# Attention layer of a four-layer graph network: the exponentials are also written to PSUM, and the product with the values reads them there

### Which function is being tuned?

```python
def _L0_gnn_ref(embeds, qW, kW, vW, rows, cols):
    q = (embeds[rows] @ qW).reshape(e, HEADS, dh)
    k = (embeds[cols] @ kW).reshape(e, HEADS, dh)
    v = (embeds[cols] @ vW).reshape(e, HEADS, dh)
    scores = jnp.clip(jnp.einsum('ehd,ehd->eh', q, k), -10.0, 10.0)
    exp_s = jnp.exp(scores)
    norms = jax.ops.segment_sum(exp_s, rows, num_segments=nvar)[rows]
    w = exp_s / (norms + 1e-08)
    res = jax.ops.segment_sum(w[:, :, None] * v, rows, num_segments=nvar).reshape(nvar, d)
    return embeds + res
...
x = _layernorm(x + _L0_gnn_ref(x, L0_gnn_qW, L0_gnn_kW, L0_gnn_vW, src, dst), axis=-1)
```

### What does the change do?

ScalarE takes the exponential twice: first into columns 384 to 399 of the chunk's PSUM bank `Q`, which the queries (columns 0 to 383) leave free, with the signal `a_exp`; then into `pay` in SBUF as before, with a new signal `a_den`. VectorE's product of the values reads the weights from the PSUM copy and waits for the first of the two. The transposes of `pay`, and the next use of `score`, wait for the second.

```diff
--- before.py
+++ after.py
@@ -795,7 +795,10 @@
             s_st = [ph.sem(f"st{u}") for u in range(U)]
             v_pick, v_prod, v_red, v_clip, v_pay, v_scan = (ph.sem("v_" + n) for n in ("pick", "prod", "red", "clip", "pay", "scan"))
             t_q, t_z, t_fwd, t_back = (ph.sem("t_" + n) for n in ("q", "z", "fwd", "back"))
-            a_exp, a_msg, a_out = (ph.sem("a_" + n) for n in ("exp", "msg", "out"))
+            a_exp, a_den, a_msg, a_out = (ph.sem("a_" + n) for n in ("exp", "den", "msg", "out"))
+
+            def weight(s):
+                return Q[s][:, K * D:K * PAY].rearrange("p (k h) -> p k h", k=K)
             rel_c = rel_row.rearrange("(c e) -> c e", e=CH)
             keep_c = keep0_row.rearrange("(c e) -> c e", e=CH)
             out_c = scan_out0.rearrange("(c p k) d -> c p (k d)", p=P, k=K)
@@ -857,6 +860,7 @@
                         after(e, v_scan, c - 1)
                         e.matmul(Z[c % 2][0:PAY, :], ones_b[:, 0:PAY], keep[c % U][:, :], start=True, stop=True).then_inc(t_z, 1)
                         e.wait_ge(v_pay, c + 1)
+                        e.wait_ge(a_den, c + 1)
                         after(e, a_msg, c - 1)
                         for k in range(K):
                             ins = e.transpose(M[c % 2][0:PAY, k * P:(k + 1) * P], pay[c % 2][:, k, :], ident[:, :])
@@ -895,7 +899,7 @@
                         e.tensor_tensor(prod[:, :, :], Q[s][:, 0:K * D].rearrange("p (k d) -> p k d", k=K), got[c % U][:, :, 0:D],
                                         ALU.mult).then_inc(v_prod, 1)
                         e.wait_ge(v_prod, c + 1)
-                        after(e, a_exp, c - 1)
+                        after(e, a_den, c - 1)
                         e.tensor_reduce(score[s][:, :, :], prod[:, :, :].rearrange("p k (h d) -> p k h d", h=HEADS), AX_X, ALU.add).then_inc(v_red, 1)
                         e.wait_ge(v_red, c + 1)
                         e.scalar_tensor_tensor(score[s][:, :, :], score[s][:, :, :], -10.0,
@@ -908,7 +912,7 @@
                         e.wait_ge(a_exp, c + 1)
                         e.tensor_tensor(pay[s][:, :, 0:D].rearrange("p k (h d) -> p k h d", h=HEADS),
                                         got[c % U][:, :, D:2 * D].rearrange("p k (h d) -> p k h d", h=HEADS),
-                                        pay[s][:, :, D:PAY].unsqueeze(3).to_broadcast([P, K, HEADS, DH]), ALU.mult).then_inc(v_pay, 1)
+                                        weight(s).unsqueeze(3).to_broadcast([P, K, HEADS, DH]), ALU.mult).then_inc(v_pay, 1)
                     scan(NCH0 - 1)
 
                 @block.scalar
@@ -931,7 +935,9 @@
                         s = c % 2
                         e.wait_ge(v_clip, c + 1)
                         after(e, t_fwd, c - 1)
-                        e.activation(pay[s][:, :, D:PAY], score[s][:, :, :], ACT.Exp).then_inc(a_exp, 1)
+                        after(e, v_pay, c - 1)
+                        e.activation(weight(s), score[s][:, :, :], ACT.Exp).then_inc(a_exp, 1)
+                        e.activation(pay[s][:, :, D:PAY], score[s][:, :, :], ACT.Exp).then_inc(a_den, 1)
                         e.wait_ge(t_fwd, c + 1)
                         after(e, v_scan, c - 1)
                         e.activation(msg[s][:, :], M[s][0:PAY, :], ACT.Copy).then_inc(a_msg, 1)
```

### What did one profiled run look like?

How to read it: one execution, slowest core, us unless ns; L and a number is a source line. 1 busy time by engine, 2 the same in 40 slices (tenths; PEclk the granted TensorE clock), 3 DMA queues, 4 the chain that set the end, 5 groups by cost and what they waited for, 6 DMA issues and landing times. The chain is left out here.

```text
span 12153.8 us, 129981 instructions
## 1 busy us (share of the span) xinstructions
PE 8667.7 (71%) x34411; PEld 6504.9 (54%) x34411; DVE 5721.3 (47%) x10781; ACT 2670.7 (22%) x5194; POOL 8498.6 (70%) x8582
## 2 busy tenths in 40 slices
PE   2136666666499999978999999799999925444542
PEld 2125555555366666646666666666666613333331
DVE  4975555555533333324333333333333345555555
ACT  0002222222122222222222222122222213333332
POOL 1047777777777777765777777677777757777776
PEclk9997555555555555555555555555555555555555
DMA  3036666666433333322333333233333313333332
GB/s 100 0 106 159 159 159 158 159 159 159 123 92 93 93 93 93 93 67 69 93 93 93 93 93 92 76 93 93 93 93 93 92 44 82 82 82 81 81 82 48
DMA packets 1017000, 1189.05 MB, mean 98 GB/s; under 512 B 481524, under 2 KB 834195, under 8 KB 1015919
## 3 DMA queue, kind: packets, MB, share of 16 engines
q0 software_dynamic: 305536, 521.41, 18.5%
q1 hardware_dynamic: 637239, 599.52, 15.2%
q10 hardware_dynamic: 73504, 59.80, 1.9%
HBM read 751.68 MB, written 428.15 MB: 97 GB/s over the span
## 5 line engine op out<-in xcount | busy, mean ns | idle before, releaser
L833 POOL DMA_INDIRECT e_got<-kv_tab,dst_cols x1664 | 1928.4, 1159 | 512.8 <-issue 512.5
L1058 POOL DMA_INDIRECT e2a_got<-x_tab,e2a_idx x1616 | 1525.0, 944 | 616.2 <-issue 492.2
L1686 POOL DMA_INDIRECT e_got<-h_tab,e_idx x1616 | 1527.1, 945 | 537.0 <-issue 452.2
L1058 POOL DMA_INDIRECT e2b_got<-x_tab,e2b_idx x1616 | 1525.1, 944 | 508.4 <-issue 492.2
L1058 POOL DMA_INDIRECT e_got<-x_tab,e_idx x1616 | 1524.8, 944 | 506.4 <-issue 492.2
L862 PE MATMUL e_M<-ident,e_pay 128*100 128x128 f32 x1664 | 440.8, 418 | 784.6 <-DVE e_pay L909 783.7
L1078 PE MATMUL e_EA<-we_We,e_attr 33*128 33x96 f32 x3232 | 880.2, 450 | 87.8 <-DMA e_attr<-in_attr_T 87.8
L1078 PE MATMUL e2a_EA<-we_W_edge,e2a_attr 33*128 33x96 f32 x3232 | 880.2, 450 | 3.4 <-DMA e2a_attr<-in_attr_T 3.3
L1078 PE MATMUL e2b_EA<-we_W_edge,e2b_attr 33*128 33x96 f32 x3232 | 880.2, 450 | 3.3 <-DMA e2b_attr<-in_attr_T 3.3
L1078 PEld LDWEIGHTS e_EA<-we_We,e_attr 33*128 33x128 f32 x3232 | 783.3, 324 | 178.4 <-issue 90.3
L843 PE MATMUL e_Q<-e_window,e_pick 128*128 128x96 f32 x3328 | 787.7, 418 | 93.8 <-DMA e_window<-q_tab 91.7
(11 more groups left out here) (348 smaller groups left out, 16077.3 us busy)
## 6 DMA issues: line engine op xcount, KB each, us to landing
scan_out<-e_out SPq DMA_DIRECT2D x416, 200.0 KB, 3.3
e_window<-q_tab SPq DMA_DIRECT2D x1664, 48.0 KB
scan_out<-e_out SPq DMA_DIRECT2D x404, 194.0 KB, 2.3
scan_out<-e_out SPq DMA_DIRECT2D x404, 192.0 KB, 2.2
scan_out<-e2a_out SPq DMA_DIRECT2D x404, 192.0 KB, 2.2
scan_out<-e2b_out SPq DMA_DIRECT2D x404, 192.0 KB, 2.2
e_rel<-rel_row ACTq DMA_DIRECT2D x416, 128.0 KB, 3.2
e_attr<-in_attr_T SPq DMA_DIRECT2D x404, 66.0 KB
```

The lines of the kernel that those rows point to most:

```text
L833: e.indirect_dma_start(got[u][:, k, :], None, kv_tab, bass.IndirectOffsetOnAxis(dst_c[:, c * K + k:c * K + k + 1], axis=0)).then_inc(s_g[u ...
L1058: e.indirect_dma_start(got[u][:, k, :], None, x_tab, bass.IndirectOffsetOnAxis(idx[u][:, k:k + 1], axis=0)).then_inc(s_g[u], 16)
L1686: e.indirect_dma_start(got[u][:, k, :], None, h_tab, bass.IndirectOffsetOnAxis(idx[u][:, k:k + 1], axis=0)).then_inc(s_g[u], 16)
```

### How long did it take before?

| what | value |
|---|---|
| time, median of 3 (lowest to highest) | 12157.37 us (12149.76 to 12157.71) |
| the profiled execution, its span | 12155.61 us, 12153.8 us |
| busy in the whole span: PE, DVE, ACT, POOL | 8667.7, 5721.3, 2670.7, 8498.6 us |
| busy from 801 to 3243 us (stage e0, 2442 us): PE | 1647.00 us |
| the same: DVE, ACT, POOL | 1390.01, 543.59, 1928.39 us |
| the same: mean share of the DMA engines, bytes moved | 0.61, 159 GB/s |
| idle time before e0's 1,664 gathers (put down to issue) | 512.8 us |

### What did the forecast say?

GpSimd was taken to bound the stage with the 1,664 gathers: 1928.4 us busy plus 512.8 us issue, together 2441 us. 12157 - 358 us of gather excess gave 11799 us; allowing for the pick matrix, the forecast was 11815 us, range 11785 to 11890.

### Faster or slower?

Run time went down by 2.7%.

The changed kernel takes 11830.36 us (median of 8 runs, 11820.44 to 11834.12), the kernel before 12156.51 us (median of 8, 12149.76 to 12167.21): a ratio of 0.973 with a 95% interval of 0.9719 to 0.9741, or 326 us less.

What follows compares the result with a forecast made beforehand.

Steps and rivals of the forecast that it cites:

- the sum before that deduction: Whole kernel: 12157 - 358 = 11799 us, before about 20 us was allowed for gathers meeting the pick matrix.

### Why was the prediction right?

**The main cause.** The kernel is 326 us faster because gathers on GpSimd are no longer held by VectorE's product of the values. That product had both operands in SBUF and stood in line behind VectorE's segmented scan. Before, it held 411 of the stage's 1,664 gathers, 348 us in all; with the weights in PSUM it holds none. With the weights put back into SBUF, in a tile of their own, and all else as changed, the kernel took 12162.09 us, no less than before.

**What bounds the stage: right.** The forecast took the stage to be GpSimd's busy time and issue time end to end. It was so before (1928.4 + 512.8 us) and after (1596.4 + 512.9 us). Nothing else became the limit: TensorE needs 3.97 us of the 5.07 us that a chunk now takes, and the DMA share rose to 0.68 at 183 GB/s.

**The size: right.** The sum was 1,664 gathers times 215 ns, 358 us, less about 20 us for gathers that would meet the pick matrix. The gathers lost 332 us, and 25.6 us of excess over 944 ns stayed. Of the 358 us the product had held up 348, and the pick matrix most of the rest already before the change. The forecast had supposed 0.25 us in a fifth of the 416 chunks. It was 0.16 us on average in a third of them: 141 gathers, 22.9 us. With the pick made by a form that does not hold gathers the kernel took 11799.87 us. That is as good as the 11799 us of the sum before that deduction; that the two agree within 1 us is partly luck, since the medians of the kernel before differ by 4 us between the sets of runs.

**The mechanism: right about the operand, incomplete about the timing.** The forecast said that two SBUF operands hold a gather up, and the last layer's product, with its weights in PSUM, supported it: 0.51 us into a gather that took 0.94 us. That row was weaker support than it looked, since the product began after the part of a gather in which it can be held, and another short instruction stood between it and the scan. A nearer row was in the stage itself: its first product, queries by keys, reads the queries from PSUM, and of 153 gathers that came to that part while it ran none was held. The forecast did not ask why a product of 0.53 us costs a gather 0.87 us. The answer is that the product holds the gather from before its own start. While it is in line behind the scan of 1.28 us, with its weights written, gathers are stopped until the product has ended. Where the weights were written before the scan began, all 320 gathers that came more than 0.2 us into the scan were held; of 29 that came there before the weights were written none was. The kernel before, with one more wait that keeps the product out of the line until the scan has ended, took 11824.99 us, as fast as with PSUM, though both operands are still in SBUF. So two things were needed for nearly all of the loss, two SBUF operands and a product ready in line, and taking away either ends it.

**Why every chunk lost.** The product held a gather in nearly every chunk (411 of 416). Our reading, which no run tests, is that the two engines keep step: a held gather delays the next ones, and VectorE's next chunk waits for the gather that lands last (1013.5 us of such waits before, 684.9 after), so that the next chunk finds a gather in the same place. With the added wait the product could still hold a gather in the last 0.35 us of its run, but only 24 gathers were held by it, for 1.4 us in all. Of the 29.7 us of excess that this kernel kept, 25.7 us were gathers held by the pick matrix, as in the changed kernel.

**Which operand, and which part of a gather.** The gathers took 1165 ns on average with a product of two SBUF inputs in line behind the scan, and 959 ns with one. The Trainium skill, page "SBUF — State Buffer", section "Who interferes with whom", says that a VectorE instruction with two SBUF inputs contends with a GpSimd instruction that reads SBUF, and that one with at most one SBUF input outside the two-port modes does not. The traces agree, if these indirect gathers count as reading SBUF; their indices lie there. The same section of the Trainium skill infers that such a product does not stop the writing of DMA descriptors. That doesn't clear an indirect gather: the product held them for 348 us, each at a place about 0.13 us into it. Held at the later place, 0.12 us before a gather's end, were only gathers beside the pick matrix. No more than 7 gathers came there late in the run of an SBUF product, too few to test the inference. The section of the Trainium skill also exempts the form of tensor_scalar that writes out its accumulator, and with that form the pick held none of 294 gathers.

**What stays open.** Whether a product in line behind some other instruction than the scan holds gathers as early wasn't tried. That the place 0.13 us into a gather is its reading of the indices is a guess from the timing; no run separates it. Nor does any record show what is held, a port or something else: the runs show the operand's memory, the order and the times.

### What carries over to other kernels?

When an engine that issues indirect DMAs bounds a stage, sort its instructions by duration before anything else. If some are much longer than the rest, and each of them ends a fixed time after some VectorE instruction, suspect that instruction and not the cost of the DMA. Three remedies worked here: one operand of the product put into PSUM, a wait that keeps the product out of the line behind a long instruction, and for the pick matrix a form that doesn't hold gathers, though it is slower (745 against 493 ns, and 30 us gained). The mean (1159 ns here) hides such a pattern; beside it the minimum and median (942 and 946 ns) reveal it.

### What did the runs show of the hardware that was not expected?

- A VectorE product with two SBUF operands that was ready and next in line held GpSimd's gathers from about 0.2 us after the start of the scan ahead of it, about 1.0 us before its own start (320 of 320 gathers; 0 of 29 where it wasn't ready yet). The same product, kept out of the line, did so only from 0.2 us after its start.
- A gather held by the product ended 0.82 us after it, wherever in the hold the gather had begun, so a hold can cost more than the instruction lasts: the longest gather took 2.47 us. Gathers near their end when the pick matrix ran were held too, and ended 0.12 us after it (27 in the kernel before).
- A single wait for the scan, which adds some 0.1 us to each chunk on VectorE (its idle time before the product goes from 0 to 43.2 us over the stage), was worth 336 us.
